# Expert biases as one rounded product over stacked halves

## What was changed

The biases `b2` are laid three times into one tile, at partitions 0, 32 and 64, and split: GpSimd rounds all of them, and VectorE puts what the rounding lost into partitions 32 to 39. The routing weights get the matching stack `cw3`: the rounded weights in columns 0 and 32, what their rounding lost in column 64, and the exact weights in column 96. One transpose of 128 columns takes the place of one of eight, so that one rounded product over 128 partitions gives high x high, low x high and high x low together. VectorE makes the stack of a chunk in three operations (`stacked_weights`), for the first chunk in the last attention body, for the others at half steps 4, 12 and 48; the transposes are at half steps 1, 8, 17 and 52. ScalarE copies rows 96 to 103 (the exact weights) for the way over DRAM, and all rows as the rounded `cwT`. GpSimd clears `b2` and `cw3` at the start, and the small loads and all that follow them in SyncE's queue wait for that.

New semaphores and the higher count of `small_in` (6 becomes 8) are left out.

```diff
-    CWT_BY, CWT_OUT_BY = (1, 1, 17, 52), (1, 1, 17, 52)
+    CWT_BY, CWT_OUT_BY, CW3_BY = (1, 8, 17, 52), (1, 8, 17, 52), (None, 4, 12, 48)
+    B2_AT = 10
     OT_BY, DIV_BY, CT_BY, CT_OUT_BY = 3, 3, 10, 10
...
         b13 = sb("b13", [P, NX, 4])
-        b2 = sb("b2", [NE, D])
+        b2 = sb("b2", [P, D])
+        b2s = sb("b2s", [P, D], f32r)
+        cw3 = sb("cw3", [P, CT, P], f32r)
         sb2 = sb("sb2", [P, 1])
...
-        cwT = OT[0:NE].rearrange("p a g s -> p (a g s)")
+        cwT = Kx[:, 1, 0:H // 2, :].rearrange("p a b -> p (a b)")
+        cwF = OT[96:96 + NE].rearrange("p a g s -> p (a g s)")
         xn2 = [hiS[n][:].bitcast(fp32).rearrange("p a b -> p (a b)") for n in range(2)]
...
                 sp.dma_start(xs[:, n * q:(n + 1) * q, :], x_d[:, n * q:(n + 1) * q, :]).then_inc(x_in[n], DMA)
-            sp.dma_start(b2[:], b2_d).then_inc(small_in, DMA)
+            sp.wait_ge(idle_zero, 6)
+            for row in (0, 32, 64):
+                sp.dma_start(b2[row:row + NE, :], b2_d).then_inc(small_in, DMA)
             sp.dma_start(sb2[:], sb2_d).then_inc(small_in, DMA)
...
                 sp.wait_ge(cwT_done, c + 1)
-                sp.dma_start(cwd[:, c * CW:(c + 1) * CW], cwT[:, c * CW:(c + 1) * CW]).then_inc(cw_out[c], DMA)
+                sp.dma_start(cwd[:, c * CW:(c + 1) * CW], cwF[:, c * CW:(c + 1) * CW]).then_inc(cw_out[c], DMA)
...
                     store(c - 1)
-                if 0 < c < EARLY:
+                if c < EARLY:
                     weights_out(c + 1)
             weights_out(0)
-            weights_out(1)
             for c in range(NC):
...
                 pool.memset(V[n][:, :, :, HD:HD + 1], 1.0).then_inc(idle_zero, 1)
+            pool.memset(b2[:], 0.0).then_inc(idle_zero, 1)
+            pool.memset(cw3[:].bitcast(fp32), 0.0).then_inc(idle_zero, 1)
+
+            def split_b2():
+                pool.wait_ge(small_in, 8 * DMA)
+                pool.tensor_scalar(b2s[:], b2[:], 1.0, 0.0, ALU.mult, ALU.add).then_inc(b2_split, 1)
...
                     split_w13(b + 3)
+                if at(b, 0):
+                    split_b2()
...
                 act.wait_ge(otr_mm, TB * (NB - 1 if c < 2 else NB))
-                act.activation(cwT[:, c * CW:(c + 1) * CW], bank[CWT_BANK[c]][0:NE, :], ACT.Identity)\
-                 .then_inc(cwT_done, 1)
+                act.activation(cwF[:, c * CW:(c + 1) * CW], bank[CWT_BANK[c]][96:96 + NE, :], ACT.Identity)
+                act.activation(cwT[:, c * CW:(c + 1) * CW], bank[CWT_BANK[c]][:], ACT.Identity).then_inc(cwT_done, 1)
...
+            def stacked_weights(c):
+
+                T = slice(c * CT, (c + 1) * CT)
+                dve.wait_ge(idle_zero, 6)
+                dve.wait_ge(cw_done, 1 if c < EARLY else 2)
+                if c > 0:
+                    dve.wait_ge(cwT_mm, c)
+                high = cw3[:, :, 0:64].rearrange("p t (r x) -> p t r x", r=2)[:, :, :, 0:NE]
+                dve.tensor_copy(high, cw[:, T].unsqueeze(2).to_broadcast([P, CT, 2, NE])).then_inc(cw_hi, 1)
+                dve.wait_ge(cw_hi, c + 1)
+                dve.tensor_tensor(cw3[:, :, 64:64 + NE], cw[:, T], cw3[:, :, 0:NE].bitcast(fp32), ALU.subtract)
+                dve.tensor_copy(cw3[:, :, 96:96 + NE].bitcast(fp32), cw[:, T]).then_inc(cw3_ready, 1)
+
             dve.wait_ge(cst_in, 2 * DMA)
...
                         guards(i - GUARD_AT)
+                    if at(b, 1) and i == B2_AT:
+                        dve.wait_ge(b2_split, 1)
+                        dve.tensor_tensor(b2s[32:64, :], b2[32:64, :], b2s[32:64, :].bitcast(fp32), ALU.subtract)\
+                           .then_inc(b2_low, 1)
                     if i == PARTS1_AT and has(b, 0):
...
                         expert_weights(0)
+                        stacked_weights(0)
...
                     expert_weights(1)
+                if half_step in CW3_BY:
+                    stacked_weights(CW3_BY.index(half_step))
...
                 if isinstance(b, int) and b == NB - 1:
-                    pe.wait_ge(cwT_done, 2)
+                    pe.wait_ge(cwT_done, 1)
                 elif later(TB * b + qt):
...
                     pe.wait_ge(m_split, 4 * (b + 2) + 2)
+                if isinstance(b, int) and b == NB - 1:
+                    pe.wait_ge(cwT_done, 2)
                 for k in range(TB):
...
             def cwT_chunk(c):
-                pe.wait_ge(cw_done, 1 if c < EARLY else 2)
+                pe.wait_ge(cw3_ready, c + 1)
                 if c == 0:
                     pe.wait_ge(rt_ready, NB - 1)
+                if c == 1:
+                    pe.wait_ge(cc_ready, TB * NB)
                 if c == 2:
                     pe.wait_ge(rt_ready, NB)
                 if c == EARLY:
                     pe.wait_ge(yo_ready, 2)
                 for k in range(CT):
-                    last = pe.transpose(bank[CWT_BANK[c]][0:NE, k * P:(k + 1) * P], cw[:, c * CT + k, :], ident[:])
+                    last = pe.transpose(bank[CWT_BANK[c]][:, k * P:(k + 1) * P], cw3[:, k, :].bitcast(fp32), ident[:])
                 last.then_inc(cwT_mm, 1)
...
                     pe.wait_ge(cwT_done, c + 1)
-                    pe.matmul(bank[Y_BANK][:], b2[:], cwT[:, c * CW:(c + 1) * CW], start=True, stop=False)
+                    pe.matmul(bank[Y_BANK][:], b2s[:], cwT[:, c * CW:(c + 1) * CW], start=True, stop=False)
                 if (c, n) == (NC - 1, NX - 1):
...
             pe.wait_ge(w2_in, DMA)
-            pe.wait_ge(small_in, 6 * DMA)
+            pe.wait_ge(small_in, 8 * DMA)
+            pe.wait_ge(b2_low, 1)
             for c in range(NC):
```

More of the change, by code:

```diff
@@ L268, in block_kernel @@
         cwT_mm = sem("cwT_mm")
+        cw_hi = sem("cw_hi")
+        cw3_ready = sem("cw3_ready")
+        b2_split = sem("b2_split")
+        b2_low = sem("b2_low")
         cwT_done = sem("cwT_done")
@@ L742, in _ @@
             act.wait_ge(w13lo, NX)
-            act.wait_ge(small_in, 6 * DMA)
+            act.wait_ge(small_in, 8 * DMA)
             act.wait_ge(gb_ready, 1)
@@ L946, in guards @@
                     dve.wait_ge(g_chain, 5)
-                    dve.wait_ge(small_in, 6 * DMA)
+                    dve.wait_ge(small_in, 8 * DMA)
                     dve.tensor_scalar(gbias[:], gb_t, sb2[:, 0:1], None, ALU.mult).then_inc(gb_ready, 1)
```

## The program it belongs to

```python
h = _layernorm(x) * (1 + ca) + sa
x = x + ga * attention(h)
h = _layernorm(x) * (1 + cb) + sb
# experts, xt = h as 2048 tokens x 128
scores = softmax(xt @ gate_w.T)
idx = top_k(scores + gate_b, 2)[1]
weights = take_along_axis(scores, idx)
cw = sum(one_hot(idx, 8) * weights[..., None], axis=1)      # token x expert
h1 = einsum('td,efd->etf', xt, w1) + b1[:, None, :]
h3 = einsum('td,efd->etf', xt, w3) + b3[:, None, :]
a = swiglu(h1 * h3)
y = einsum('etf,edf->etd', a, w2) + b2[:, None, :]
routed = einsum('te,etd->td', cw, y)                        # holds cw @ b2
x = x + gb * (routed + shared)
```

## Baseline

| what | value |
|---|---|
| median of three executions | 337.44 us |
| profiled execution, its own time | 334.36 us |
| its span | 332.6 us |
| PE busy | 306.2 us (92%) |
| DVE busy | 281.5 us (85%) |
| ACT busy | 214.0 us (64%) |
| POOL busy | 206.8 us (62%) |
| chain that ended last | PE 55%, DVE 22%, issue 9%, POOL 7%, ACT 4% |
| the fourth chunk's bias product on that chain | at 301.48 us, 1.05 us |

### Profiler output for the unedited kernel

One profiled execution on the slowest core, in us unless ns is written; L12 is line 12 of the kernel. 1 busy time (PEld: TensorE's weight loads), 2 busy tenths in 40 slices (PEclk: granted clock), 3 DMA queues, 4 the chain that ended last, 5 costly groups with the idle time before them and its releaser, 6 DMA issues.

```text
span 332.6 us, 6305 instructions
## 1 busy us (share of the span) xinstructions
PE 306.2 (92%) x1884; PEld 221.4 (67%) x1884; DVE 281.5 (85%) x563; ACT 214.0 (64%) x403; POOL 206.8 (62%) x295
## 2 busy tenths in 40 slices
PE   1798999999999999999999999999999998999983
PEld 1656777777677776766676867766767675776751
DVE  6799787887887888788837799999689999999993
ACT  4638778797978878775754744555466663555451
POOL 2186458574746757478693367658977555767681
PEclk9959999999999999999999999999999999999999
DMA  6810001100000000000000322122122211222210
GB/s 201 294 79 2 5 2 31 41 2 5 4 1 5 2 2 2 1 4 3 2 4 0 100 64 74 40 80 63 48 80 69 60 64 47 72 75 63 69 59 32
DMA packets 9579, 15.39 MB, mean 46 GB/s; under 512 B 3112, under 2 KB 3888, under 8 KB 9424
## 3 DMA queue, kind: packets, MB, share of 16 engines
q1 hardware_dynamic: 9408, 14.80, 14.6%
q10 hardware_dynamic: 144, 0.26, 0.3%
HBM read 13.67 MB, written 1.12 MB: 44 GB/s over the span
## 4 chain that ended last, share of the span: by engine, by line
PE 55%; DVE 22%; issue 9%; POOL 7%; ACT 4%; DMA 1%; DVEq 0%; ACTq 0%; POOLq 0%
PE bank L1277 8%; PE bank L1249 8%; PE bank L1176 7%; PE bank L1180 7%; PE bank L1177 7%; PE bank L1261 6%; DVE M L890 4%; PE bank L1462 4%; DVE F L1142 3%; DVE F L1094 3%; DVE F L1102 3%; POOL F L544 2%; POOL F L553 2%; DVE F L1097 2%; PE bank L1309 1%
## 5 line engine op out<-in xcount | busy, mean ns | idle before, releaser
L890 DVE TENSOR_REDUCE M<-bank 128x2 f32<-128x512 f32 x128 | 85.3, 682 | 19.2 <-PE bank L1249 19.0
L635 ACT ACTIVATE F<-bank 128x512 f32<-128x512 f32 x128 | 73.8, 599 | 17.4 <-PE bank L1261 15.9
L553 POOL TENSOR_TENSOR F<-F 128x512 f32<-128x512 f32 x35 | 45.7, 1307 | 51.1 <-DVE F L1142 38.6
L1249 PE MATMUL bank<-Kx,Qst 128*128 128x512 f32 x128 | 60.4, 474 | 6.6 <-DVE M L890 5.0
L755 ACT ACTIVATE F<-bank,b 128x512 f32<-128x512 f32 x36 | 24.8, 689 | 52.9 <-PE bank L1180 52.9
L1261 PE MATMUL bank<-Qst,Kx 128*128 128x256 f32 x256 | 52.1, 285 | 0.4 <-ACT F L635 0.4
L1261 PEld LDWEIGHTS bank<-Qst,Kx 128*128 128x128 f32 x256 | 47.0, 189 | 6.5 <-ACT F L635 1.3
L544 POOL TENSOR_TENSOR F<-F,cwB 128x512 f32<-128x512 f32 x32 | 47.3, 1478 | 0.4 <-DVE F L1097 0.4
L463 POOL TENSOR_SCALAR Kx<-stage,cols 128x256 fp32r<-128x256 f32 x96 | 45.5, 493 | 0.0
L460 POOL TENSOR_TENSOR Qst<-stage,zcol 128x256 fp32r<-128x256 f32 x24 | 14.7, 614 | 43.7 <-DVE stage L873 43.7
L1462 PE MATMUL bank<-F,w 128*128 128x512 f32 x72 | 37.3, 601 | 2.8 <-POOL F L553 2.6
(11 more groups left out here) (147 smaller groups left out, 618.7 us busy)
## 6 DMA issues: line engine op xcount, KB each, us to landing
cwB<-cw_scratch SPq DMA_DIRECT2D x32, 256.0 KB, 3.3
F<-in_w SPq DMA_DIRECT2D x1, 2304.0 KB, 10.0
Qst<-mhl SPq DMA_DIRECT2D x64, 4.0 KB
xs<-in_x SPq DMA_DIRECT2D x3, 256.0 KB, 4.2
out_y<-ga_b SPq DMA_DIRECT2D x3, 256.0 KB, 3.7
w<-in_w SPq DMA_DIRECT2D x1, 576.0 KB, 10.9
ga_b<-ga_scratch SPq DMA_DIRECT2D x1, 512.0 KB, 4.0
xs<-in_x ACTq DMA_DIRECT2D x1, 256.0 KB, 3.8
```

What stands on the lines that cost most here:

```text
L553: pool.tensor_tensor(av[r], X[r], sg[r], ALU.mult).then_inc(a_ready, 1)
L635: act.activation(pt[i % PE_RING], bank[ST_BANK + i % 2][:], ACT.Exp, scale=SCALE)\
L890: dve.tensor_reduce(out=M[:, par, i % 2, 2 * (i // 2):2 * (i // 2) + 2], in_=bank[S_BANK + i % 2][:].rearrange("p (a k) -> p a k", a=2), a ...
L1249: pe.matmul(bank[S_BANK + i % 2][:], Qst[par][:, g, qt * P:(qt + 1) * P], Kx[:, par, 2 * pair:2 * pair + 2, :].rearrange("p a b -> p (a b) ...
```

## Timing with the edit

The edit cost 0.85% of the run time.

The changed kernel takes 339.25 us, median of 13 executions (337.43 to 340.16). The kernel before, run beside it, takes 336.01 us, median of 13 (334.40 to 337.52). The ratio is 1.0085, with a 95% interval of 1.0064 to 1.0106: slower by 0.85%, about 3 us. The forecast was no change, 336.1 to 338.7 us; it started from 337.44 us, the median of three executions of the kernel before, and with thirteen that median is 1.4 us lower. The profiled execution took 337.44 us and has a span of 335.6 us, against 334.36 us and 332.6 us.

What follows compares the result with a forecast made beforehand. It took TensorE and the almost equally full VectorE to bound the expert stage. TensorE's -1.6 + 0.1 to 0.4 us and VectorE's +0.2 + 0.1 us, partly overlapped, gave about 0: 337.4 us, range 336.1 to 338.7.

Steps and rivals of the forecast that it cites:

- TensorE would allow -1.6 + 0.1 to 0.4 us: Expert stage: two on-chain bias products save about 0.8 us each; the first transposes' delay gives 0.1 to 0.4 us back.
- partial overlap: Closing step for the expert stage: TensorE's gain and VectorE's added time partly overlap, giving about 0 us.
- VectorE allows +0.2 + 0.1 us: Third chunk's operations fill 192 to 218 us to 26.2 us; the last chunk's, after 281 us, reach 28.1 of 28.00.
- the slack at the start: Start of the expert stage: VectorE, 10.17 busy of 12.40 us, absorbs the delay; put at 1 us in the slower case.
- about 0.7 us a chunk: VectorE, each chunk: three small added operations, judged from one of 128x96 elements that took 0.26 us.
- ScalarE's second copy: ScalarE reads each chunk twice, 0.57 us more a chunk, and has room for it.
- holding up a first-layer copy by about 0.7 us: Expert stage: one pair of ScalarE's reads of a chunk delays a first-layer copy by about 0.7 us.
- the later start of the big loads: Big loads start later because of the change; claimed to fall into slack, with no time given.
- The strongest way to slower: Expert stage: VectorE is the real limit, all four stacks and the held-up copy land on it, 338.9 us; slower overall 0.29.

## Looking back

### Why the prediction was wrong

**The main cause.** The expert stage runs at the pace of VectorE's queue, and the change puts twelve small operations into that queue (three for each of the four chunks, a chunk's stack of routing weights) to shorten products on an engine whose shortening is worth nothing there. From the last routing operation to the last weighting product on VectorE (the operation it does once per expert, 36 times) the kernel before took 142.32 us and the changed one 144.28 us: 1.96 of the 3.0 us between their profiled executions. With the twelve operations alone added to the kernel before, that stretch grew by 1.27 us and the kernel took 338.92 us (1.0072 times); with nine of the twelve left out of the changed kernel, it shrank by 1.38 us. The rest of the profiled difference is 0.88 us at the end, where TensorE's last products ran at half the clock, and 0.16 us ahead of the stage.

**"TensorE would allow -1.6 + 0.1 to 0.4 us."** The price of one bias product was right (1.05 us in full precision, 0.23 us rounded), and its worth was wrong. With a rounded product alone in the kernel before, at 0.42 us each, the stage took 142.34 us against 142.32 us. TensorE stood on the chain for the first forty microseconds of the stage, but VectorE was at the same pace. The prediction allowed for that when it let the slower of the two engines decide. By that rule its sum gives +0.3 us; "partial overlap" then took it to 0 without a reason.

**"VectorE allows +0.2 + 0.1 us."** This is the step that failed. It set the added time against VectorE's idle time in windows of 26 and 28 us, as 25.52 busy of 26.00, and took the first two stacks for covered by the slack at the start. In the kernel before, the profile shows not one wait of VectorE in those two windows: the idle 0.48 us is 14 pieces of 0.04 us or less between one operation and the next, so that 98% busy was full. Only the first stack met slack, a wait of 1.00 us for ScalarE; the second comes behind it. The measured steps in the changed kernel were 0.66 us for the first two stacks together, 0.68 us for the third and 0.63 us for the fourth, to within 0.1 us of slips in between, where the sum had nothing, 0.2 and 0.1 us. Nothing gives them back: the changed kernel's lag behind the kernel before was 1.37 us at the 6th weighting product and 1.40 us at the 23rd. Three waits of about 1.26 us for GpSimd stand between the two, and they are as long in both kernels.

**Three small VectorE operations, "about 0.7 us a chunk".** By themselves they hold the queue 0.41 us (0.19, 0.19 and 0.17 us, partly overlapped), less than forecast, since they are smaller than the 0.26 us operation that the estimate used. In the changed kernel the third stack still cost 0.68 us; 0.18 us of it is a wait for nothing that the profile shows, directly ahead of the weighting product, and it stays open. The stack need not be its cause: with the late stacks left out, a wait of 0.30 us stands ahead of a later weighting product. About 0.25 us of the first step come from TensorE's wait of 0.46 us for the first stack ahead of its transposes: they are there with the late stacks left out (0.23 us), and absent with the stacks alone in the kernel before.

**ScalarE's second copy "with room", but holding up a first-layer copy by about 0.7 us.** The room is right for the stage: with the way over DRAM started ahead of the second copy the weights came 0.7 us earlier and the stage took 144.33 us, no less than 144.25 us. With the late stacks left out and the second copies kept, the lag behind the kernel before grew by no more than 0.13 us from the 2nd to the 21st weighting product. Whether the later start of the big loads falls into slack, as forecast, was not tested: executions of one kernel differ by more than 2 us ahead of the stage.

**The end was not in the sum at all.** TensorE's last two second-layer products took 3.35 us at a granted clock of 0.57 over the window, against 2.40 us at the full 2.4 GHz; its two levels are 1.2 and 2.4 GHz. TensorE had waited 3.69 us ahead of them, 2.62 us before. With that wait filled with products that nobody reads, they took 2.40 us again and the kernel 337.38 us, 1.0043 times the kernel before in place of 1.0085. The Trainium skill, page "TensorE: Matmul & The Clock Gate", section "What's actually happening", has the array throttled by default and released by activity; the trace agrees, as filling the wait kept the clock up. How much of the medians' difference this is, is not settled: in the profiled executions it is 0.91 us, between the quickest executions with and without the filling 1.0 us (336.43 and 337.43 us), and between the medians 1.87 us. A changed kernel with the same filling, and with the store of the routing weights to DRAM started earlier, came out at 1.0072, and the intervals of the two overlap.

**The strongest way to slower** that the prediction named, VectorE as the real limit with all stacks landing on it, was the mechanism that came true. That its 338.9 us is near the measured 339.25 us is luck. Its own terms (2.8 us, less 1 us, and 0.7 us for the held-up copy) add up to 2.5 us, not to the 1.5 us that it put on top of 337.44 us; and the kernel before measured 336.01 us, so that the change was 3.2 us. Of its terms a stack was put at 0.7 us and measured 0.41 us alone, the copy showed no such cost, and the end was not in it.

### What to carry to other kernels

Where two engines are both over 95% busy, follow one recurring operation through the trace and ask whether its start moves when the other engine's work is changed. Look at the waits that the profile names: VectorE had none in the two windows and was full there at 98% busy, so that its idle share was no room for new operations. For TensorE this doesn't hold: it shows 26.00 busy of 26.00 us from 192 to 218 us before and after, though its bias product there became 0.8 us shorter; only the experiment told that it had time to spare. A small operation cost nothing where this engine waited anyway a little later (the first stack), and its whole time where it didn't. And when the work around an engine's last long wait shifts, look at the clock of its last products, as TensorE lost about 1 us there with no change to those products themselves.

### What the runs showed of the hardware

**The clock fell in or just behind some of TensorE's last waits, and not by their length.** Ahead of the last products TensorE waited 2.62 us in the kernel before and kept the full clock; with the stacks alone added it waited 2.71 us and lost it less than a microsecond after it had resumed, so that the products took 3.35 us. With waits of 3.26 us (rounded product alone) and 3.59 us (late stacks left out) they took 3.78 us, wholly at the lower clock. But the longest wait, 3.69 us in the changed kernel, was followed by about 0.5 us at the full clock and products of 3.35 us. So the length of the wait alone does not order the losses, nor does it clearly part 2.62 from 2.71 us; what does is open.

**A clamp on VectorE takes longer while GpSimd works.** The same clamp of 128x512 elements (L1140) in VectorE's timeline of the changed kernel, first with GpSimd idle but for its first 0.1 us, then with GpSimd busy throughout:

```profile
189.38 0.43 DVE L1140 TENSOR_SCALAR F<-F 128x512 f32<-128x512 f32 x1
...
193.63 0.95 DVE L1140 TENSOR_SCALAR F<-F 128x512 f32<-128x512 f32 x1
```

The Trainium skill, page "Trainium Architecture — The Big Picture", section "What this means for kernel authors", says that VectorE and GpSimd share a port pair under an exclusive lock; the doubled time (0.43 and 0.95 us) fits a shared port, though these rows do not show the lock itself. Not every operation stretches: the one that adds the bias out of the bank and multiplies (L1129) took 0.74 us at 183.13 us, with GpSimd idle, and 0.74 us at 190.71 us, with GpSimd busy.

**Executions differ ahead of the expert stage.** The last routing operation started at 182.18 us in the kernel before, at 183.85 us with the stacks alone added and at 185.29 us with the rounded bias product alone, although no instruction on the way there differs but one small GpSimd operation in the last. It started at 184.91 us in the kernel before with its last wait filled, where no instruction on the way differs. Windows of the kernel before and, below, of the one with the rounded product alone, with the granted clock third from the right:

```profile
16.00:30.00 14.00, 11.96 (x48) 8.04 (x48) 13.27 (x36) 7.23 (x15) 8.91 (x15) 0.76 0.17 69
```

```profile
16.00:30.00 14.00, 11.70 (x40) 7.78 (x40) 12.14 (x34) 6.01 (x14) 7.58 (x13) 0.63 0.13 53
```

TensorE's low clock near the start held longer in the second: between 24 and 28 us it was 1.00 in the first and 0.57 in the second. The distance between the two went on growing, to 3.2 us at about 71 us, and hardly changed after that. What it hangs on in the attention part is open. It is as large as the effect studied here, so that only stretches that start behind it were compared between traces.
